# Attention and mixture-of-experts layer: zeroed sums, place columns, first weight split and table loads moved

**Trace summary.** One profiled execution on the slowest core, in us unless ns is written; L12 is line 12 of the kernel. 1 busy time (PEld: TensorE's weight loads), 2 busy tenths in 40 slices (PEclk: granted clock), 3 DMA queues, 4 the chain that ended last, 5 costly groups with the idle time before them and its releaser, 6 DMA issues. The chain is left out here.

```text
span 1472.4 us, 32436 instructions
## 1 busy us (share of the span) xinstructions
PE 1313.4 (89%) x12357; PEld 879.0 (60%) x12357; DVE 979.1 (67%) x1861; ACT 981.4 (67%) x1150; POOL 816.9 (55%) x744
## 2 busy tenths in 40 slices
PE   6569999999999999999724899999999999999990
PEld 3333344444444443333413788888888888888880
DVE  5865676666666664222486787787778777777865
ACT  2568787777777777999312567666766767676650
POOL 4646667677676774111202566665666666566631
PEclk9979999999999999999856999999999999999995
DMA  3003100001000000000163566766776777677716
GB/s 120 19 15 105 66 23 30 23 27 30 27 30 23 26 23 20 25 23 26 58 236 137 195 207 225 247 213 207 243 239 209 222 238 228 202 239 243 214 32 228
DMA packets 118613, 181.98 MB, mean 124 GB/s; under 512 B 11812, under 2 KB 94628, under 8 KB 118520
## 3 DMA queue, kind: packets, MB, share of 16 engines
q1 hardware_dynamic: 101016, 161.99, 31.9%
q0 software_dynamic: 17504, 18.71, 6.3%
HBM read 155.44 MB, written 27.05 MB: 124 GB/s over the span
## 5 line engine op out<-in xcount | busy, mean ns | idle before, releaser
L455 ACT ACTIVATE EX<-psS 128x1024 f32<-128x1024 f32 x512 | 501.8, 1025 | 116.6 <-PE psS L921 113.1
L1610 PE MATMUL psG<-xh,wh 128*128 128x256 f16 x1248 | 342.4, 274 | 6.7 <-DVE wl L1463 5.3
L1610 PE MATMUL psG<-xh,wl 128*128 128x256 f16 x1248 | 342.4, 274 | 0.0
L1610 PE MATMUL psG<-xl,wh 128*128 128x256 f16 x1248 | 342.3, 274 | 0.0
L949 PE MATMUL psO<-EX,V 128*17 128x256 f32 x4096 | 272.1, 384 | 0.0
L1463 DVE SCALAR_TENSOR_TENSOR wl<-wf,wh 128x2048 f16<-128x2048 f32 x117 | 266.7, 2280 | 0.0
L1284 ACT ACTIVATE wh<-wf 128x2048 f16<-128x2048 f32 x117 | 224.1, 1915 | 33.8 <-DMA wf<-w 33.8
L921 PE MATMUL psS<-QT,KT 64*128 64x512 f16 x1024 | 194.8, 389 | 13.1 <-ACT EX L455 6.0
L1310 ACT ACTIVATE sg<-psG 128x512 f32<-128x512 f32 x156 | 93.1, 597 | 163.8 <-PE psG L1610 163.8
L1594 PE MATMUL psY<-wh,hh 128*128 128x256 f16 x624 | 170.9, 274 | 2.3 <-ACT yr L1297 2.3
L1594 PE MATMUL psY<-wl,hh 128*128 128x256 f16 x624 | 170.9, 274 | 0.0
(11 more groups left out here) (231 smaller groups left out, 1879.9 us busy)
## 6 DMA issues: line engine op xcount, KB each, us to landing
wf<-w SPq DMA_DIRECT2D x117, 1024.0 KB, 7.1
xA<-x SPq DMA_DIRECT2D x32, 128.0 KB, 2.0
sum_dram<-zero SPq DMA_DIRECT2D x4, 1024.0 KB, 4.8
X<-x_dram SPq DMA_DIRECT2D x1, 4096.0 KB, 15.5
wf<-sum_dram SPq DMA_DIRECT2D x8, 512.0 KB, 7.3
y<-X SPq DMA_DIRECT2D x8, 512.0 KB, 5.5
xC<-x SPq DMA_DIRECT2D x28, 128.0 KB, 2.2
x_dram<-x SPq DMA_DIRECT2D x28, 128.0 KB, 1.7
```

The lines of the kernel that those rows point to most:

```text
L455: nc.scalar.activation(EX[:, n % EXN, :], psS[n % 2][:].rearrange("p h q -> p (h q)"), ACT.Exp, scale=SCALE).then_inc(b_exp, 1)
L1610: mm = nc.tensor.matmul(psG[p % 2][:, g, n, :], (wh, wl)[a][:, u, n, k * F + f * P:k * F + (f + 1) * P], (xh, xl)[b][:, u, k, :], start=(k ...
```

**Starting point.**

| what | us |
| --- | --- |
| median of three runs (lowest, highest) | 1475.59 (1474.73, 1476.72) |
| the profiled execution's own time, its span | 1474.35, 1472.4 |
| PE busy, share of the span | 1313.4, 89% |
| DVE busy; ACT busy; POOL busy | 979.1; 981.4; 816.9 |
| first scores (L921); first exponential (L455) | start at 90.08; 92.07 |
| list loop on VectorE (L1441, L1443) | 752.59 to 776.57 |
| first turn of gathered rows (L1578); first expert product (L1610) | start at 792.20; 794.68 |
| ACT hTA<-psM, two of 128x128 (L421) | 0.81 |
| ACT xh<-psX, 128x512 (L1288) | 0.58 |

**Computes.**

```python
mod = (silu(c) @ wmod).reshape(4, 6, 1, -1)          # sa, ca, ga, sb, cb, gb
h = layernorm(x) * (1 + ca) + sa
x = x + ga * attention(h)       # 16 heads of 16, rotary, q and k normed, softmax
h = layernorm(x) * (1 + cb) + sb
logits = h @ gate_w                                  # 8 experts, top 2
# per chosen expert: mask of logits near the chosen one, softmax over the rest
w = sum(mult * onehot(sel))
y = einsum(silu(h @ w1[e]) * (h @ w3[e]), w2[e], w)  # only 2 of 8 experts count
return x + gb * y
```

**Modification.** It does the following:

- In attention, VectorE zeroes the two banks of psO in the preparing step of the last projected tile, ahead of a split of q and k, instead of after all steps. ScalarE evaluates one Exp of a 128x1 tile after its preparing steps.
- ScalarE writes four of the eight place columns of each list: a Square of the difference for each, and one Relu of one minus the square for the four. VectorE writes the other four and all token columns. TensorE waits for both. VectorE computes one more small tile (nplace) before the lists. ScalarE's first two weight conversions come after its part of the lists.
- Behind the last list, VectorE computes the differences of the logits, half of the kept mask and one list first, then the low parts of the first expert's weights; the other half of the mask comes after the rows' low part. ScalarE takes the Exp of the differences, and then a Silu of a 128x1 tile, before it converts the first rows instead of after.

```diff
--- before.py
+++ after.py
@@ -47,6 +47,7 @@
 TILES_B = BLOCKS * RC
 LIST = 8
 LISTS = 2 * NT // LIST
+ROWS_ACT = 4
 GC = 16
 GROUP = 2 * NT // GC
 ROUND = 1.5 * 2.0 ** 23
@@ -113,6 +114,7 @@
         modT = sb("modT", [P, 2, KD, B])
         xA = sb("xA", [P, 2, D])
         xC = sb("xC", [P, 2, D])
+        warm = sb("warm_exp", [P, 1])
         eps = sb("eps", [P, 1])
         mhalf = sb("mhalf", [P, 2 * H])
         bnA = sb("bnA", [P, 6])
@@ -456,6 +458,8 @@
                                          scale=SCALE).then_inc(b_exp, 1)
             for w in STEPS_A:
                 start(w)
+            act.wait_ge(setup, 3)
+            nc.scalar.activation(warm[:], eps[:], ACT.Exp)
             for w in ALL:
                 body(w)
                 if w.b == BODIES - TPB:
@@ -688,6 +692,11 @@
                     if w.s == 0:
                         dve.wait_ge(s_w, 16 * 5)
                     add_v(w.proj)
+                if w.proj == TPB:
+                    dve.wait_ge(a_v, TPB + 1)
+                    for n in range(2):
+                        ins = nc.vector.memset(psO[n][:], 0.0)
+                    ins.then_inc(o_zero, 1)
                 if w.norm is not None:
                     low_qk(w.norm)
                 if w.proj is not None:
@@ -834,10 +843,6 @@
                 if w.s == 2:
                     mod_rows()
                 start(w)
-            dve.wait_ge(a_v, TPB + 1)
-            for n in range(2):
-                ins = nc.vector.memset(psO[n][:], 0.0)
-            ins.then_inc(o_zero, 1)
             for w in ALL:
                 body(w)
             d = LAST - 1
@@ -1140,6 +1145,8 @@
         posf = sb("posf", [P, 2, NT])
         tileb = sb("tileb", [P, 2, NT])
         placeb = sb("placeb", [P, 2, NT])
+        nplace = sb("nplace", [P, 2, NT])
+        away = sb("away", [P, 2, ROWS_ACT, P], F16)
         isrow = sb("isrow", [P, 2, LIST, P], F16)
         token = sb("token", [P, 2, LIST, TILES_B], F16)
         listg = sb("listg", [P, GROUP, TILES_B])
@@ -1171,6 +1178,7 @@
         hh = sb("hh", [P, 2, FC, ROWS], F16)
         hl = sb("hl", [P, 2, FC, ROWS], F16)
         yr = sb("yr", [P, 2, RC, D])
+        warm = sb("warm", [P, 1])
 
         psR = ctx.enter_context(nc.psum_tensor("psR", [P, 2 * NT, E], F32))
         psX = ctx.enter_context(nc.psum_tensor("psX", [P, KD, ROWS], F32))
@@ -1180,6 +1188,9 @@
 
         s_gb = sem("s_gb")
         l_row = sem("l_row")
+        l_place = sem("l_place")
+        l_away = sem("l_away")
+        l_row_act = sem("l_row_act")
         l_sum = sem("l_sum")
         l_come = sem("l_come")
         l_go = sem("l_go")
@@ -1297,11 +1308,24 @@
                     ins = nc.scalar.activation(yr[:, v, r, :], psY[v][:, r, :], ACT.Copy, scale=mrow[:, v, r:r + 1])
                 ins.then_inc(m_y, 1)
 
+
+            act.wait_ge(l_place, 1)
+            for c in range(LISTS):
+                if c >= 2:
+                    act.wait_ge(l_sum, c - 1)
+                for k in range(ROWS_ACT):
+                    n, t = (c * LIST + k) // NT, (c * LIST + k) % NT
+                    ins = nc.scalar.activation(away[:, c % 2, k, :], K.upto16[:], ACT.Square, bias=nplace[:, n, t:t + 1])
+                ins.then_inc(l_away, 1)
+                act.wait_ge(l_away, c + 1)
+                nc.scalar.activation(isrow[:, c % 2, 0:ROWS_ACT, :], away[:, c % 2, :, :], ACT.Relu, bias=cnt[:, 65:66], scale=-1.0).then_inc(l_row_act, 1)
+
             for n in range(W2):
                 high(0, 0, n)
-            high_x(0, 0)
             act.wait_ge(r_dif, 1)
             nc.scalar.activation(dif[:], dif[:], ACT.Exp).then_inc(r_exp, 1)
+            nc.scalar.activation(warm[:], cnt[:, 0:1], ACT.Silu)
+            high_x(0, 0)
 
             def body(u, i, more):
                 for p in range(STEPS_E):
@@ -1430,7 +1454,9 @@
             link(nc.vector.tensor_scalar(tileb[:], posf[:], 1.0 / P, -0.5 + 0.5 / P, ALU.mult, ALU.add))
             link(nc.vector.tensor_scalar(tileb[:], tileb[:], ROUND, None, ALU.add))
             link(nc.vector.tensor_scalar(tileb[:], tileb[:], -ROUND, None, ALU.add))
-            link(nc.vector.scalar_tensor_tensor(out=placeb[:], in0=tileb[:], scalar=-float(P), in1=posf[:], op0=ALU.mult, op1=ALU.add))
+            link(nc.vector.scalar_tensor_tensor(out=nplace[:], in0=tileb[:], scalar=float(P), in1=posf[:], op0=ALU.mult, op1=ALU.subtract))
+            nc.vector.scalar_tensor_tensor(out=placeb[:], in0=tileb[:], scalar=-float(P), in1=posf[:], op0=ALU.mult, op1=ALU.add).then_inc(l_place, 1)
+            dve.wait_ge(l_place, 1)
 
 
             for c in range(LISTS):
@@ -1438,7 +1464,8 @@
                     dve.wait_ge(l_sum, c - 1)
                 for k in range(LIST):
                     n, t = (c * LIST + k) // NT, (c * LIST + k) % NT
-                    nc.vector.tensor_scalar(isrow[:, c % 2, k, :], K.upto16[:], placeb[:, n, t:t + 1], None, ALU.is_equal)
+                    if k >= ROWS_ACT:
+                        nc.vector.tensor_scalar(isrow[:, c % 2, k, :], K.upto16[:], placeb[:, n, t:t + 1], None, ALU.is_equal)
                     g = (c * LIST + k) % GC
                     ins = nc.vector.tensor_scalar(token[:, c % 2, k, :], K.upto16[:, 0:TILES_B], tileb[:, n, t:t + 1],
                                                   K.token16[:, g:g + 1], ALU.is_equal, ALU.mult)
@@ -1467,24 +1494,28 @@
                 dve.wait_ge(m_xh, i + 1)
                 nc.vector.tensor_tensor(xl[:, u, :, :], psX[:], xh[:, u, :, :], ALU.subtract).then_inc(m_xT, 1)
 
-            for n in range(W2):
-                low(0, 0, n)
-            low_x(0, 0)
-            nc.vector.tensor_copy(come[:, 0, :], lists[:, 0, 2 * RC:3 * RC]).then_inc(l_come, 1)
-
             for n in range(2):
-                src = (LG, lg2)[n]
+                ins = nc.vector.tensor_tensor(dif[:, n, :, :], (LG, lg2)[n][:], over(val[:, n, :]), ALU.subtract)
+            ins.then_inc(r_dif, 1)
+
+            def kept(n):
                 link(nc.vector.scalar_tensor_tensor(out=tmp[:], in0=LG[:], scalar=-1.0, in1=LG[:], op0=ALU.mult, op1=ALU.max))
                 link(nc.vector.tensor_tensor(tmp[:], tmp[:], over(val[:, n, :]), ALU.max))
                 link(nc.vector.tensor_tensor(keep[:, n, :, :], over(val[:, n, :]), LG[:], ALU.subtract))
                 link(nc.vector.scalar_tensor_tensor(out=keep[:, n, :, :], in0=tmp[:], scalar=2.0 * JITTER, in1=keep[:, n, :, :],
                                                     op0=ALU.mult, op1=ALU.is_ge))
-                ins = nc.vector.tensor_tensor(dif[:, n, :, :], src[:], over(val[:, n, :]), ALU.subtract)
-            ins.then_inc(r_dif, 1)
-
+
+            kept(0)
 
             link(nc.vector.scalar_tensor_tensor(out=come_f, in0=no, scalar=float(B * S), in1=come_f, op0=ALU.mult, op1=ALU.add))
             link(nc.vector.tensor_copy(lists[:, 2, 0:TILES_B], come_f))
+            for n in range(W2):
+                low(0, 0, n)
+            low_x(0, 0)
+            nc.vector.tensor_copy(come[:, 0, :], lists[:, 0, 2 * RC:3 * RC]).then_inc(l_come, 1)
+            kept(1)
+
+
             link(nc.vector.tensor_scalar(fac, row, 1.0 / P, -0.5 + 0.5 / P, ALU.mult, ALU.add))
             link(nc.vector.tensor_scalar(fac, fac, ROUND, None, ALU.add))
             link(nc.vector.tensor_scalar(fac, fac, -ROUND, None, ALU.add))
@@ -1564,6 +1595,7 @@
             mm.then_inc(r_cum, 1)
 
             for c in range(LISTS):
+                pe.wait_ge(l_row_act, c + 1)
                 pe.wait_ge(l_row, c + 1)
                 for k in range(LIST):
                     g = (c * LIST + k) // GC
```

**Estimate beforehand.** TensorE is 99% busy in the experts, so time saved before its first expert product should reach the end almost whole. 3.0 + 4.8 + 3.5 - 1.0 = 10.3 us gained, so 1465.3 us, range 1461.5 to 1469.5.

**Outcome.** Faster: a run takes 1.1% less time than it did.

The kernel takes 1459.38 us (median of four runs, 1458.70 to 1460.26) against 1475.99 us before (1474.73 to 1476.72): a ratio of 0.9889, 95% interval 0.9872 to 0.9906, 16.6 us less. The time before is now the median of four runs; the forecast started from the median of the first three, 1475.59 us. The profiled execution took 1459.59 us, its span is 1457.7 us, 14.7 us shorter than the span before.

A forecast was written before the change was run, and what follows sets the result against it.

The forecast's parts named there:

- Zeroed sums and early Exp table: Start of attention: scores released at about 87.0, table loads under them, first exponential near 89.0 instead of 92.07; 3.0 us gained.
- Lists: Row lists: half the place columns leave VectorE, which still sets the pace; 5.1 us less 0.3 for one more link.
- GpSimd freed from waiting behind the splits: Behind the lists: gate and first gather no longer end after weight splits; 3.5 of 4.1 us counted as gained.
- The gathers also start while the first weight loads still run, which may cost 1 us: Behind the lists: gathers overlap the first weight loads; entered in the sum as a loss of 1.0 us.
- The Silu table load is not on TensorE's path: First expert block, ScalarE: TensorE does not wait for the Silu table load; no term in the sum.

**Why the prediction was off by 5.9 us.**

The forecast was 1465.3 us with a range from 1461.5 to 1469.5, and the kernel takes 1459.38. The direction and three of the terms held; two steps failed, both behind the lists, and make about 4 of the 5.9 us. For the rest no step answers: the profiled execution before was itself 1.6 us under the median of its runs.

The main cause of the outcome is the stretch of idle TensorE between attention and the experts: 11.8 of the 14.7 us between the two traces come from there (5.1 from the lists, 5.5 from gathers and split, 1.2 from the first block), and experiments that put one part back showed what it is worth in its stretch: 5.1 us for the lists, 5.2 us for gathers and split (1465.44 us with the splits first again), 1.94 us for a late Exp with its table load.

- **Zeroed sums and early Exp table, 3.0 us forecast: right.** From the last hTA of the preparing steps to the first exponential it is 15.08 instead of 18.44 us, and 0.3 us is lost by the end of attention. With this part alone the kernel before took 1472.10 instead of 1475.23 us. How much of it is the zeroing and how much the Exp is not shown.
- **Lists, 4.8 us forecast: right.** The lists take 19.67 instead of 24.78 us, less about 0.26 for the added small tile. With all place columns back on VectorE the changed kernel took 1464.04 us, 4.7 us more. (The 64 pairs took 23.98 us before, where the prediction has 23.9; nothing in the sum hangs on it.) ScalarE needs 1.28 us for four squares and 1.93 us per list where 2.1 were estimated, so VectorE still paces.
- **GpSimd freed from waiting behind the splits, 3.5 us forecast: right.** From gate to the end of the second gather's issue it is 3.22 instead of 6.71 us. Before, the gate (2.23 us) ended within 0.1 us of the first split, an operation with two SBUF inputs, and the first gather's issue (3.03 us) 1.05 us after the second, about the 0.96 us that such an issue takes alone; with short operations in their place they take 0.37 and 1.19. Those operations took 3.02 us (773.14 to 776.16), and the split behind them starts only 0.3 us ahead of the end of the second gather's issue, which takes 1.18 us. The Trainium skill (SBUF — State Buffer, Who interferes with whom) says that a VectorE instruction with two SBUF inputs contends with a GpSimd instruction that reads SBUF, for ports that only one of them can hold. The trace agrees for the gate. It shows the same for the issue of a gather, which took 3.03 us with a split running and 0.96 without.
- **"The gathers also start while the first weight loads still run, which may cost 1 us": this step failed, by 3 us.** The term was a loss of 1.0 us; measured is a gain of 2.0, from rows that landed 2.33 us faster, less 0.35 us behind them. Rows were turned 2.02 us after the issue of the second gather, where it had been 4.35 us before. I looked at the loads that were still running and missed those that the splits start. A finished split sets its weight buffer free, and the queue then loads 1 MB for the third block, one load per split. In the kernel before these two loads went out at 783.51 and 785.56, ahead of the end of the gathers' issue at 787.85:

```profile
783.51 2.42 SPq L1262 DMA_DIRECT2D wf<-w  x2
...
792.20 1.09 PE L1578 MATMUL psX<-idn,xr 128*128 128x128 f32 x4 [14.86 <-DMA xr<-h_dram,come]
```

In the changed kernel they go out at 778.64 and 780.68, when the rows have landed:

```profile
778.48 1.09 PE L1610 MATMUL psX<-idn,xr 128*128 128x128 f32 x4 [9.05 <-DMA xr<-h_dram,come]
...
778.64 2.42 SPq L1273 DMA_DIRECT2D wf<-w  x2
```

With the splits put first again the rows took 4.04 us, and with the same order and only those loads held back 1.91 us. The first loads, which did overlap the gathers' issue in the changed kernel, cost the rows 0.1 to 0.35 us (2.02 to 2.28 us to land in three traces with the overlap, 1.94 without) and TensorE nothing, since the moved split ends last. The Trainium skill (DMA: Bandwidth & Descriptors, Queues, rings and completion order) says that each DMA engine takes turns between its queues packet by packet. By that rule two queued loads delay rows on another queue, and the traces agree with these landings. A small cost came with the gain: waiting for that split, it is 2.83 instead of 2.48 us from turn to first product.
- **"The Silu table load is not on TensorE's path": this step failed, by about 1.0 us.** TensorE itself does not wait for the first gate activation. But behind that activation stand two conversions of the second block's weights on ScalarE, and behind them the splits for which TensorE waits at that block. The kernel before, ScalarE, and TensorE at the second block:

```profile
799.07 0.63 ACT L1304 ACTIVATE dif<-dif 128x512 f32<-128x512 f32 x1 [5.17 <-DVE dif L1482]
...
799.72 1.28 ACT L1310 ACT_TABLE_LOAD   x1
...
801.01 0.60 ACT L1310 ACTIVATE sg<-psG 128x512 f32<-128x512 f32 x1
...
813.99 0.37 PE L1610 MATMUL psG<-xh,wh 128*128 128x256 f16 x1 [5.30 <-DVE wl L1463]
```

The changed kernel:

```profile
786.42 0.60 ACT L1334 ACTIVATE sg<-psG 128x512 f32<-128x512 f32 x1 [6.23 <-PE psG L1642]
...
799.40 0.27 PE L1642 MATMUL psG<-xh,wh 128*128 128x256 f16 x1 [4.72 <-DVE wl L1490]
```

The stretch from sg, the first gate activation, to that product is 12.98 us in both, as in all other traces. Sg came 6.33 us after the first product before and 5.11 us after it now, and the second block came 1.22 us earlier. The 24 products that sg needs had ended at 799.99 before, 5.31 us after the first one, so sg waited 0.98 us longer than they made it, for Exp and table load; after, it starts 0.04 us behind them. The other 0.24 us is the clock: it rises from 0.50 to 1.00 of full speed, and the products from one per 0.21 us to one per 0.11 us, 5.95 us after the first of them before, behind the 24th, and 4.67 us after it now, ahead of the 24th. It is the earlier Exp that took away the wait: without the added Silu the kernel took 1459.45 us, the same, and with the Exp held until the products were ready, Exp and table load stood 1.94 us in front of sg.

- **What the sum left out: the clock.** Between the last copy of psO and the routing the changed kernel gained 1.68 us that no line of the diff explains. Six-microsecond windows at the end of attention show it (stretch, length, busy times of PE, PEld, DVE, ACT and POOL, granted clock, DMA share, GB/s), before:

```profile
core 0: us, PE busy (x) PEld busy (x) DVE busy (x) ACT busy (x) POOL busy (x), PEclk, DMA share, GB/s
...
718.00:724.00 6.00, 5.76 (x22) 4.58 (x21) 3.36 (x4) 1.07 (x2) 3.22 (x3) 0.72 0.06 22
```

and after:

```profile
716.00:722.00 6.00, 4.69 (x25) 3.75 (x23) 4.85 (x8) 1.07 (x2) 3.49 (x3) 1.00 0.06 22
```

The granted clock is 0.72 of full speed in the one and 1.00 in the other, that is, part of the window at 1.2 instead of 2.4 GHz, and 16 products there took 5.40 and 3.72 us. The eight traces show both: about 5.4 us in the kernel before and in the three runs with the splits first, with the splits first and the reloads held, and with the late Exp; 3.72 us in the changed kernel, without the Silu, with the attention part alone, and with all columns on VectorE. Of the seven kernels with the moved zeroing, three show the low clock there and four the full one, so the change does not settle it; what does stays open. The times of the kernels with the splits first and with the late Exp hold this 1.7 us beside what was put back, so what a part is worth is read from its own stretch. Together with the first loads, which came 1.25 us earlier in the trace before than in the one after, and a profiled execution before that was 1.6 us under its median, this bounds how well two single traces can account for 16.6 us: the four explained terms add to 3.07 + 4.85 + 5.47 + 1.22 = 14.6 us of the 14.7 between the traces, and the clock's 1.68 us is offset by the later first loads and a slower way to the first column.

**What to carry to other kernels.**

When a split, a copy or any last reader of a buffer is moved, follow the transfer that it sets free and ask what that transfer will meet; here it delayed the rows that the whole next stage waited for by 2.1 to 2.3 us. In a stage where one engine stands idle before a long pipelined part, do the short work whose result starts the chain first, and let long two-input VectorE operations follow the gathers that GpSimd has to issue. A table load is paid by what stands behind it in program order, not only by the instruction that needs it: look for the next wait of the bounding engine two or three steps down, and move the last activation of the other table early. Where the load then runs has to be read from the trace: behind the lists it slipped into idle time by itself, and at the start of attention it stood behind the wait for the first scores until an activation on a small tile was put ahead.

**What the runs showed of the hardware.**

- ScalarE's table load can run well before the data of the activation behind it is there, but does not always. Without any warming Silu it ran at 780.54, right after the previous activation, and the activation came at 786.51, when its products were ready. In the kernel before, at the start of attention, ScalarE stood idle for 3.49 us ahead of the load at 90.77, and what ended the idle time, by the profile's releaser, were the first scores, the data of the Exp behind it. What decides between the two stays open. The Trainium skill (ScalarE: Activation LUTs, What ACT_TABLE_LOAD costs) gives about 1.28 us for the load, as measured here, and further time for a drain; with the load directly in front of its activation, 799.72 to 801.01, no further time shows.
- The issue of an indirect gather is held by a VectorE operation with two SBUF inputs of 2.28 us until that operation ends: 3.03 us instead of 0.96, ending about 1.05 us after the operation, alike in the kernel before and in the kernels with the attention part alone, with the splits first, and with the splits first and the reloads held.
- The granted clock at the end of attention was either full or reduced for a few microseconds in otherwise equal code, worth 1.7 us, in four of eight traces each.
